# A graph layer: GpSimd's gathers limited to 20 steps ahead of TensorE, with one signal a step

### Which function is being tuned?

```python
def _L0_gnn_ref(h, weight, norm, src, dst, rel_type):
    transformed = jnp.einsum('ni,rio->rno', h, weight)
    msg = transformed[rel_type, src] * norm
    out = jax.ops.segment_sum(msg, dst, num_segments=h.shape[0])
    return out
x = _layernorm(x + _L0_gnn_ref(x, L0_gnn_weight, edge_weight1, src, dst, edge_type_16), axis=-1)
```

### What was edited?

TensorE signals after every step, where it signalled after about every fourth or fifth. GpSimd waits ahead of every gather of tiles 0 to 8 of a part (one wait serves tiles 8 and 9), where it waited ahead of every fifth row. It waits for the step that last used the row buffer, as before, and now also for the step 20 before the one that the gather serves. The gathers of block 0 have no such wait in either version. `signals(n)` is the count on the semaphore once step `n` is done; `ends` is the list of steps that signal, so VectorE's and ScalarE's waits on `tiles_summed` also follow it.

```diff
-    FIRST_ENDS = (4, 9, 13, 17, 22, 26, 30, 34)
...
-    ends = [n for n, (b, step) in enumerate(flat)
-            if (step.row in FIRST_ENDS if b == 0 else step.column >= BT or step.row % PT == 4) or n == len(flat) - 1]
+    ends = list(range(len(flat)))
     ends_before = [sum(1 for end in ends if end < n) for n in range(len(flat))]
...
     EVAC_LAG = 4
+    LEAD = 20
...
-            def buffers_left(b, row):
-
-                used = [row_done[b - 1, r] for r in range(row, row + 5) if (b - 1, r) in row_done]
+            def buffer_left(b, row):
+
+                used = [row_done[b - 1, r] for r in ([row, row + 1] if row % PT == SURE else [row]) if (b - 1, r) in row_done]
+                n = start_of[b] + next(t for t, step in enumerate(plan[b]) if step.row == row and step.column < BT)
+                used.append(n - LEAD)
                 if used:
                     pool.wait_ge(tiles_summed, signals(max(used)))
...
-                    if row % 5 == 0:
-                        buffers_left(b, row)
+                    if j <= SURE:
+                        buffer_left(b, row)
```

More of the change, by code:

```diff
@@ L119, in build @@
     PAD_DST = 1 << 19
-    assert FIRST_ENDS[-1] == CT - 1 <= BT - 1 and GROUPS % OPEN == 0 and PARTS == GROUPS * NB
+    assert CT <= BT and GROUPS % OPEN == 0 and PARTS == GROUPS * NB
     assert SROWS * SROW == E and SP * SC == SROWS and 2 * HALF == BOUNDS <= 192 and E % PACK == 0
```

### Where does the old version spend its time?

One profiled execution on the slowest core, in us unless ns is written; L12 is line 12 of the kernel. 1 busy time (PEld: TensorE's weight loads), 2 busy tenths in 40 slices (PEclk: granted clock), 3 DMA queues, 4 the chain that ended last, 5 costly groups with the idle time before them and its releaser, 6 DMA issues.

```text
span 2057.5 us, 33711 instructions
## 1 busy us (share of the span) xinstructions
PE 1951.8 (95%) x11962; PEld 1812.3 (88%) x11962; DVE 1268.4 (62%) x3579; ACT 273.1 (13%) x557; POOL 1540.8 (75%) x1649
## 2 busy tenths in 40 slices
PE   4899999999999999999999999999999999999998
PEld 4799999999889888998898898888898888988887
DVE  5666666665666666666566656566565666665654
ACT  1211111111111111111111111111111111111110
POOL 7777777777777777777777777777777777777774
PEclk8999999999999999999999999999999999999999
DMA  6534434433443343334333444334333433343332
GB/s 203 151 113 117 114 112 118 113 113 112 117 113 113 113 117 113 114 113 117 112 114 113 117 113 114 112 112 118 113 113 112 118 113 113 112 117 113 112 111 77
DMA packets 107715, 239.00 MB, mean 116 GB/s; under 512 B 31226, under 2 KB 55642, under 8 KB 107482
## 3 DMA queue, kind: packets, MB, share of 16 engines
q0 software_dynamic: 77760, 212.43, 36.1%
q1 hardware_dynamic: 29342, 21.02, 3.5%
q10 hardware_dynamic: 440, 3.32, 0.4%
HBM read 230.23 MB, written 9.72 MB: 117 GB/s over the span
## 4 chain that ended last, share of the span: by engine, by line
POOL 39%; PE 36%; issue 17%; DMA 4%; POOLq 2%; DVE 2%; ACT 1%; SPq 0%
POOL rows L559 39%; PE ps_a L985 24%; PE ps_z L944 7%; PE ps_z L946 4%; DMA rows<-in_x,idx 3%; POOLq L601 1%; DMA w_raw<-in_L_gnn_weight 0%; PE ps_m L928 0%; DVE a_lo L754 0%; DVE spread L788 0%; SPq L479 0%; POOLq L602 0%; ACT a_hi L859 0%; DVE w_parts L777 0%; SPq L480 0%
## 5 line engine op out<-in xcount | busy, mean ns | idle before, releaser
L559 POOL DMA_INDIRECT rows<-in_x,idx x1614 | 1532.6, 950 | 492.0 <-issue 482.3
L985 PE MATMUL ps_a<-spread,rows 128*128 128x96 f32 (+7 forms) x5700 | 1066.9, 320 | 67.9 <-DMA rows<-in_x,idx 35.1
L985 PEld LDWEIGHTS ps_a<-spread,rows 128*128 128x128 f32 x5700 | 876.8, 192 | 147.4 <-DVE spread L788 44.1
L944 PE MATMUL ps_z<-w_parts,a_hi 128*128 128x512 f32 x1568 | 803.7, 514 | 1.0 <-DVE a_lo L754 1.0
L788 DVE TENSOR_SCALAR spread<-ps_i,key,meta 128x96 f32<-128x96 f32 (+8 forms) x1415 | 543.8, 446 | 19.7 <-PE ps_a L985 19.6
L754 DVE TENSOR_TENSOR a_lo<-ps_a,a_hi 128x512 fp32r<-128x512 f32 x392 | 251.2, 683 | 479.4 <-ACT a_hi L859 478.9
L946 PE MATMUL ps_z<-w_parts,a_lo 128*128 128x256 f32 x1568 | 439.3, 280 | 0.0
L859 ACT ACTIVATE a_hi<-ps_a 128x512 fp32r<-128x512 f32 x392 | 212.4, 593 | 1230.0 <-PE ps_a L985 1230.0
L944 PEld LDWEIGHTS ps_z<-w_parts,a_hi 128*128 128x128 f32 x1568 | 298.6, 190 | 5.0 <-DVE a_lo L754 1.1
L946 PEld LDWEIGHTS ps_z<-w_parts,a_lo 128*128 128x128 f32 x1568 | 298.6, 190 | 1.8
L985 PE MATMUL ps_a<-w_raw,rows 128*128 128x208 f32 (+7 forms) x1452 | 273.8, 317 | 12.1 <-DMA rows<-in_x,idx 9.4
(11 more groups left out here) (75 smaller groups left out, 263.1 us busy)
## 6 DMA issues: line engine op xcount, KB each, us to landing
rows<-in_x,idx POOLq DMA_INDIRECT x1614, 2.8
xr<-in_x SPq DMA_DIRECT2D x48, 128.0 KB
out<-z_rows SPq DMA_DIRECT2D x48, 128.0 KB
w_raw<-in_L_gnn_weight SPq DMA_DIRECT2D x16, 256.0 KB, 3.2
raw<-packed SPq DMA_DIRECT2D x192, 20.0 KB
packed<-in_src ACTq DMA_DIRECT2D x1, 805.7 KB, 6.7
packed<-in_dst ACTq DMA_DIRECT2D x1, 805.7 KB, 7.8
packed<-in_edge_type ACTq DMA_DIRECT2D x1, 805.7 KB, 9.7
```

The source lines that it names most:

```text
L559: pool.indirect_dma_start(rows[:, row, :], None, x, bass.IndirectOffsetOnAxis(ap=index, axis=0)).then_inc(arrived, 16)
L944: pe.matmul(zk, a_hi[:, ak, h, r, :], w_parts[:, r, h, :, :].rearrange("p a f -> p (a f)"), start=n == 0, stop=False, skip_group_check=True)
L985: ins = pe.matmul(ps_a[:, g % OPEN, h, (begin - zero) * R:(stop - zero) * R], rows[:, step.row, h * P:(h + 1) * P], spread_at(n)[:, (begin ...
```

### What were the times without the change?

| | |
|---|---|
| median of 3 runs | 2059.74 us (2059.63 to 2060.13) |
| the profiled execution, its own time | 2059.23 us |
| its span in the trace | 2057.5 us |
| TensorE matmuls, busy | 1951.8 us (95%) |
| GpSimd, busy | 1540.8 us (75%) |
| VectorE, busy | 1268.4 us (62%) |
| ScalarE, busy | 273.1 us (13%) |
| chain that ended last | GpSimd 39%, TensorE 36%, issue 17%, DMA 4% |
| granted TensorE clock, mean | 0.994 |

### What did the forecast say?

The prediction took GpSimd's gathers, without slack, to bound the kernel and summed 2060 + 9 + 3 - 2 = 2070 us, between 2062 and 2080; chances: slower 0.86, within 0.2% 0.10, faster 0.04.

### Faster or slower?

New time over old: 1.0045, so close to no change.

The changed kernel takes 2069.56 us (median of 8 runs, 2068.22 to 2069.97) against 2060.07 us for the kernel before (8 runs, 2059.63 to 2060.89): ratio 1.0045, 95% interval 1.0034 to 1.0056, or 9.5 us more. The profiled execution has a span of 2067.9 us against 2057.5.

The account below looks back on a forecast made before the run.

Parts of the forecast that it names:

- GpSimd bounds the kernel, and one idle stretch of it moves the end by as much: Whole run: GpSimd's gathers and issue fill 2024.6 of 2057.5 us, so idling GpSimd once delays the end equally.
- The added waits are free: GpSimd's gathers: added, already satisfied waits do not lengthen the period of 1.254 us, so they cost nothing.
- rival of 10 ns for each added wait: High side, on GpSimd: each added wait costs 10 ns, 28 a block, adding 13 us; no chance of its own given.
- The limit holds at the start only: The limit of 20 binds while TensorE is slow at the start and lets go from block 2 on.
- 9 us at step 71, at 84 us: Block 1: with a lead of about 28 steps, step 71's gather waits for step 51 until 93 us, losing 9 us.
- 3 us more over the rest of block 1: Other 27 steps of block 1: TensorE needs 1.06 us a step, GpSimd 0.95, so 3 us more are lost.
- 2 us back from finer signals: Blocks 0 and 1: finer signals free VectorE's eleven buffers earlier, giving TensorE back perhaps 2 us.
- the rival that the stalls come from coarse signals: Block 0: one signal a step runs TensorE 8 to 10 us earlier; time stays 2060 us (within 0.2%: 0.10).

### Why was the prediction right, and where its terms were not?

The main cause: GpSimd issues gathers without a gap from 3 us on to 23 us before the end. Held for 10.1 us at 50 to 71 us by the limit of 20 steps, its last gather starts 10.3 us later (2044.7 against 2034.4 us), and the kernel takes 9.5 us more (2069.56 against 2060.07 us). With the limit raised to 44 steps, where it never holds, and all else as in the changed kernel, the time was that of the kernel before (2055.47 against 2055.86 us on one chip). The longest of the waits, 8.44 us above the normal gap, falls into a standstill of TensorE in block 0, and that goes back to the weights' loads: VectorE splits weights that are still coming in before it moves a finished part out of PSUM, the memory in which TensorE sums. A step here is the multiplication of one tile of 128 edges into PSUM, a part is up to ten tiles and a block four parts, and the lead is the number of the step being gathered for less the number of steps done.

- **"GpSimd bounds the kernel, and one idle stretch of it moves the end by as much": right.** The profile gives GpSimd 75% busy and TensorE 95%, which would name TensorE. But every gather of 950 ns has 0.30 us of issue behind it, and 1614 times 1.254 us is 2024.6 of 2057.5 us (the first four gathers of block 0, with another index tile, are not in this count). With eight gathers left out of the changed kernel, all its matmuls kept, it took 2055.50 us, equal to the kernel before on the same chip (2055.86); the 10.0 us of gathers pay back the 10.1 us held. TensorE takes up the difference by waiting longer for rows, 65.7 us in the changed kernel against 53.3 before; this idle time is an effect.
- **"The added waits are free": right.** With the limit at 44 steps, so that it never holds, but every added wait and signal in place, the kernel took 2055.47 against 2055.86 us, ratio 0.9998 (0.9988 to 1.0007). Idle time ahead of the gathers was 491.7 us in 1614, against 492.0 in the trace of the kernel before. The rival of 10 ns for each added wait, 13 us in all, fell with it.
- **"The limit holds at the start only": right.** Behind step 46's gather at 71.29 us none is held in the changed kernel. Even with a limit of 12 steps only the first gather of block 1 was held. The lead in the kernel before, counted from its trace, is 30 steps at 71 us, 22 to 28 at 80 to 150 us, 20 for the last time at 197 us, and from 400 us on 3 to 9, but for the last gathers with up to 11. A limit of 20 allows 19 by this count.
- **"9 us at step 71, at 84 us": the size near, the place wrong.** The prediction took a lead of 28 steps at 84 us, which the trace has, eight too many at 1.06 us a step. The wait is met earlier, at the gather of step 46 (the first of block 1's second part), which was issued at 60.35 us in the kernel before while step 26 was done at 70.6 us there: 10 us. TensorE stands still then, in the changed kernel until 64.64 us, for a half of PSUM that is not yet moved out. At step 71 it would have been 7 us by the trace of before: its gather was issued at 85.5 us and step 51 was done 7 us later. The prediction counted the lead once, at 84 us, instead of comparing times gather by gather. The peak of the lead would not have led there either: it is 30 steps at 71 us, where the hold would be 8.6 us, and only 23 at step 46, where the consumer is at a standstill. It also overlooked that the lead jumps at each part: in most parts tiles 8 and 9 are absent and the shared tile needs no gather, yet all three have steps, so GpSimd can go from step 42 to step 46 in one gather.
- **"3 us more over the rest of block 1": it was 0.** The prediction let the loss grow over the other 27 steps, because TensorE needs 1.06 us a step there and GpSimd 0.95. This added holds that overlap, and step 71's was not the longest. Take as a gather's hold the time from its issue in the kernel before to the end of the step that it would wait for. Once one gather is held, all later ones are late by the same amount, and each next one is held further only if its own hold is longer. So the loss is the largest hold, 10 us, and not the sum; the four waits of the changed kernel (0.89, 0.03, 0.75 and 8.44 us) are the stages in which it was reached. From the trace of before the holds are about 10.2 us at step 46, 5 to 9.6 us over steps 47 to 101 and 3 to 4 us near step 110, all below the largest.
- **"2 us back from finer signals": nothing came back that the runs can show.** With the limit out of force the gain over the kernel before was 0.4 us, which is nothing within an interval that reaches from 2.5 us gained to 1.4 lost. VectorE's wait for TensorE in the main group fell from 19.6 to 5.4 us, but TensorE was no earlier: its first product started at 85.46 us, against 84.80 before. Its two long stalls in block 0, 6.17 and 5.62 us against 6.16 and 5.48 before, end with VectorE's move of a finished part out of PSUM (`a_lo`). The steps that end a part there (9, 17, 26 and 34) already had a signal in the kernel before, which signalled after every fourth or fifth step in block 0 and after every fifth or sixth later, and `a_lo` is late behind VectorE's weight splits. So the rival that the stalls come from coarse signals, and TensorE runs 8 to 10 us earlier without them, fell too.

The total of 2070 us was met because 9 + 3 - 2 and the measured 10.1 + 0 + 0 are equal by luck. The mechanism was right: GpSimd without slack, held at the start only. Of the three terms the first had the wrong place, and the other two measured nothing.

A rival that came up with the result, that the loss is a matter of TensorE's stall in block 0 alone, fell too: with the limit in force only from block 2 on, the kernel still lost 6.4 us (2062.29 against 2055.86), by one gather that stood for 6.70 us, from 93 to 100 us. The lead gained in block 0 is above the limit until 197 us in the kernel before, and a limit that sets in within that time costs the largest hold that is left. With a limit of 12 steps the kernel lost 13.9 us, with one wait of 14.81 us, its normal gap included.

The Trainium skill, page "DMA: Bandwidth & Descriptors", section "Anatomy of one DMA — SWDGE (gpsimd) path", says that DMA engines do not wait on semaphores and that a wait takes place on the sequencer that issues the DMA. The trace agrees: the held gather shows as 8.74 us of idle GpSimd, and every gather behind it came later. The same section calls descriptor generation "small, variable" among the parts of the roughly 2 us that it gives for one DMA; it does not speak of indirect gathers. For a gather of 128 rows the trace has 950 ns of GpSimd, and with the gap of 0.30 us behind it that is what bounds this kernel; the measurement decides.

### What carries over to other kernels?

Take an engine's busy time together with its fixed gaps before you call it idle: 75% busy was a full queue here. A producer without slack must be let ahead while the consumer is slow, since the lead that it builds then (30 steps here) is work done that it cannot make up later; a limit on it that bites costs the largest single hold (limits of 12 and 20 steps cost 13.9 and 9.5 us and one of 44 nothing measurable; none between 20 and 44 was run), found by laying the producer's issue times beside the consumer's step ends, and not the sum of all holds. A look at one moment can miss it, and so can the largest lead: the hold is a time, and is longest where the consumer stands still.

### What did the runs show of the hardware beyond the expected?

- Semaphore waits that are already satisfied did not lengthen GpSimd's chain of gathers: with some 28 waits a block more, 491.7 us of idle time over 1614 gathers, 0.305 us each, as before.
- While the relations' weights load, which are issued up to 70 us, single gathers took longer: 1.48 and 1.40 us at 57 and 74 us in the changed kernel, 1.28 and 1.40 us at 60 and 72 us in the kernel before, against 0.95 us. Later in these two runs none took over 1.08 us. That the loads are the cause is not shown. With the limit at 12 steps, where GpSimd rests in part of that stretch, the gathers' busy time was 1.0 us less in all than with the limit at 44 (1528.4 against 1529.4), which is small beside the 13.9 us that this limit cost.
- The kernel before took 2060.07 us where the change was measured and 2055.86 us on the chip of the experiments. The traces have 3.5 us of that in the gathers' group (2024.6 us before, 2021.1 us there with the limit at 44), 3.2 us of it in their busy time.
